# Two units at a time: each column's product in two matmuls of 384 features instead of four of 192

### What does this kernel compute?

```python
def gcn_conv(x, edge_index, W, b, n_nodes):
    ...
    norm = dinv[src] * dinv[dst]
    h = x @ W.T
    msg = h[src] * norm[:, None]
    out = jax.ops.segment_sum(msg, dst, num_segments=n_nodes)
    return out + b
...
h = jnp.maximum(_layernorm(x, axis=-1), 0.0)
x = x + gcn_conv(relu(gcn_conv(h, ..., W1, b1)), ..., W2, b2)
h = jnp.maximum(_layernorm(x, axis=-1), 0.0)
# attention, per head: ft = h @ W_fc.T, a1 and a2 = ft . attn_l, ft . attn_r
e = jax.nn.leaky_relu(a1[src] + a2[dst], negative_slope=NEG_SLOPE)
m = jax.ops.segment_max(e, dst, num_segments=n)
ee = jnp.exp(e - m[dst])
denom = jax.ops.segment_sum(ee, dst, num_segments=n)
agg = jax.ops.segment_sum((ee / denom[dst])[:, :, None] * ft[src], dst, num_segments=n)
x = x + jax.nn.relu((h @ W_res.T + agg).reshape(n, H * D))
```

### What was edited?

In the convolutions and in attention a unit's features are now split in two halves of 384 instead of four quarters of 192, and two units are worked on together: each unit of the pair owns two of the four partition groups. TensorE waits for the rows of both units, takes their columns in turn, and releases both at the end. What lay in the old order is laid in the new one: the weights' rows on loading, the copy of the shared column's part (one ScalarE copy becomes eight), its addition (sixteen VectorE adds become one), the transposes (two become four), and in attention the copies after the division (sixteen become eight). In attention the third unit's products move behind the scores of the next quad, beside the fourth's.

```diff
+                def quarter(s, half):
+                    r0 = (s % 2 * 2 + half) * UD
+                    return slice(r0, r0 + UD)
+                def block_of(par, s, half):
+                    return ps_sum[par][quarter(s, half), s // 2 * 512:s // 2 * 512 + GF]
...
-                                eng.activation(natural[:, :], ps_x[:, 0:D], ACT.Copy).then_inc(s_nat, 1)
+                                for s in range(US):
+                                    for half in range(2):
+                                        last = eng.activation(natural[quarter(s, half), s // 2 * GF:(s // 2 + 1) * GF], ps_x[s * UD:(s + 1) * UD, half * GF:(half + 1) * GF], ACT.Copy)
+                                last.then_inc(s_nat, 1)
...
-                                    for s in range(units_of(j)):
-                                        eng.wait_ge(hot_ready[s // 2], q + 1)
-                                        eng.wait_ge(rows_in[s], q * (16 * CPU) + 16 * CPU)
-                                        for c in range(CPU):
-                                            last = add(par, s, hots[s // 2][:, (s % 2) * CPU + c, :], ring[:, s * CPU + c, :])
-                                        last.then_inc(unit_done[s], 1)
+                                    for pair in range(units_of(j) // 2):
+                                        both = (2 * pair, 2 * pair + 1)
+                                        eng.wait_ge(hot_ready[pair], q + 1)
+                                        for s in both:
+                                            eng.wait_ge(rows_in[s], q * (16 * CPU) + 16 * CPU)
+                                        for c in range(CPU - 1):
+                                            for s in both:
+                                                add(par, s, c)
+                                        for s in both:
+                                            add(par, s, CPU - 1).then_inc(unit_done[s], 1)
...
-                                for s in range(units_of(j)):
-                                    for g in range(US):
-                                        block_ = block_of(par, s, g)
-                                        last = eng.tensor_tensor(block_, block_, natural[s * UD:(s + 1) * UD, g * GB:(g + 1) * GB], ALU.add)
-                                last.then_inc(s_used, 1)
+                                sums = sums_of(par)
+                                eng.tensor_tensor(sums, sums, natural[:, :].rearrange("p (b c) -> p b c", b=2), ALU.add).then_inc(s_used, 1)
...
-                                for b in range(2):
-                                    last = eng.transpose(turned(j)[:, :, b * 2 * UD:(b + 1) * 2 * UD].rearrange("p k (s d) -> p s k d", d=UD),
-                                                         ps_sum[par][:, b * 512:b * 512 + 2 * GB].rearrange("p (s k d) -> p s k d", s=2, d=UD))
+                                for odd in range(2):
+                                    for to in range(2):
+                                        last = eng.transpose(turned(j).rearrange("p k (b s d) -> p b k s d", b=2, d=UD)[to * PH:(to + 1) * PH, :, :, odd, :],
+                                                             sums[odd * PH:(odd + 1) * PH, :, to * GB:(to + 1) * GB].rearrange("p b (k d) -> p b k d", d=UD))
...
-                        for g in range(US):
-                            for s in range(US):
-                                c0 = g // 2 * 512 + g % 2 * GN
-                                last = eng.activation(ps_n[s * UD:(s + 1) * UD, c0:c0 + GN], o[g * UD:(g + 1) * UD, s, :], ACT.Copy)
+                        for s in range(US):
+                            for half in range(2):
+                                last = eng.activation(ps_n[s * UD:(s + 1) * UD, half * 512:half * 512 + GN], o[quarter(s, half), s // 2, :], ACT.Copy)
...
+                            def products(b, of, c, at):
+                                x0 = b * RB + at * FROW
+                                for half in range(2):
+                                    last = eng.matmul(acc_of(of, half), hot_f[:, c, of * UD:(of + 1) * UD], ring[:, x0 + half * GW:x0 + (half + 1) * GW],
+                                                      start=False, stop=True, skip_group_check=True)
+                                return last
+                            def units(b, some):
+                                for s in some:
+                                    eng.wait_ge(scaled[s], q + 1)
+                                for c in range(CPU - 1):
+                                    for s in some:
+                                        products(b, s, c, s * CPU + c)
+                                for s in some:
+                                    products(b, s, CPU - 1, s * CPU + CPU - 1).then_inc(used[s], 1)
                             def first_products(b):
-                                for s in range(min(2, early_of(j))):
-                                    unit(b, s)
-                            def next_products(b):
-                                for s in range(2, early_of(j)):
-                                    unit(b, s)
+                                units(b, range(nu // 2))
...
-                            if early_of(j) > 2:
-                                by_parity(eng, eng.snap(q % 2), next_products)
                             scores_of_terms(q + 1)
                             by_parity(eng, eng.snap(q % 2), other_products)
```

More of the change, by code:

```diff
@@ L55 @@
 GB = D // US
+GF = D // 2
 LU = -(-LAST // UD)
@@ L64 @@
 FROW = H * FH + H
-HG = H // US
+HF = H // 2
 FAR = float(1 << 60)
@@ L258, in _ @@
                     for g in range(US):
-                        eng.dma_start(weights1[g * UD:(g + 1) * UD, :, :], w1t[g * GB:(g + 1) * GB, :].rearrange("(b i) n -> i b n", i=UD)).then_inc(s_w[0], 16)
+                        f0 = g % 2 * GF + g // 2 * GB
+                        eng.dma_start(weights1[g * UD:(g + 1) * UD, :, :], w1t[f0:f0 + GB, :].rearrange("(b i) n -> i b n", i=UD)).then_inc(s_w[0], 16)
                     eng.wait_ge(u_packed, 1)
@@ L697, in units_of, with sums_of @@
                     return LU if isinstance(j, int) and j == NT - 1 else US
-                def block_of(par, s, g):
-                    c0 = (s // 2) * 512 + (s % 2) * GB
-                    return ps_sum[par][g * UD:(g + 1) * UD, c0:c0 + GB]
+                def quarter(s, half):
[3 more added lines that the diff above has]
+                    return ps_sum[par][quarter(s, half), s // 2 * 512:s // 2 * 512 + GF]
+                def sums_of(par):
+                    return ps_sum[par][:, :].rearrange("p (b c) -> p b c", b=2)[:, :, 0:GF]
                 with nc.Block() as block:
@@ L735, in _ @@
                                 eng.wait_ge(s_tr, g + 2)
-                                eng.dma_start(weights[1][g * UD:(g + 1) * UD, :, :], w2t[g * GB:(g + 1) * GB, :].rearrange("(b i) n -> i b n", i=UD)).then_inc(s_w[1], 16)
+                                f0 = g % 2 * GF + g // 2 * GB
+                                eng.dma_start(weights[1][g * UD:(g + 1) * UD, :, :], w2t[f0:f0 + GB, :].rearrange("(b i) n -> i b n", i=UD)).then_inc(s_w[1], 16)
                             eng.dma_start(biases[1][:, :], b2.rearrange("(a n) -> a n", a=1).to_broadcast([P, D])).then_inc(s_w[1], 16)
@@ L902, in weigh, with add @@
                             last.then_inc(s_y, 1)
-                        def add(par, s, hot, rows, start=False):
-                            for g in range(US):
-                                last = eng.matmul(block_of(par, s, g), hot, rows[:, g * GB:(g + 1) * GB], start=start, stop=True, skip_group_check=True)
+                        def add(par, s, c):
+                            for half in range(2):
+                                last = eng.matmul(block_of(par, s, half), hots[s // 2][:, s % 2 * CPU + c, :], ring[:, s * CPU + c, half * GF:(half + 1) * GF],
+                                                  start=False, stop=True, skip_group_check=True)
                             return last
@@ L1039, in gnn_kernel @@
             RB = QC * FROW
-            PR = H // US
-            GW = PR * FH
-            GN = PR * DH
+            GW = HF * FH
+            GN = HF * DH
             ring = sb(st, "ring", [P, 2 * RB])
@@ L1058, in gnn_kernel @@
             lift = sb(st, "lift", [UH, UD])
-            lifts = sb(st, "lifts", [P, US * PR])
+            lifts = sb(st, "lifts", [P, 2 * HF])
             first_of = sb(st, "first_of", [P, US, UH], BF16)
-            head_of = sb(st, "head_of", [UH, US, US, PR])
+            head_of = sb(st, "head_of", [UH, US, 2, HF])
             ident_b = sb(st, "ident_b", [P, P], BF16)
             nil = sb(st, "nil", [P, 2], BF16)
-            rden = sb(st, "rden", [P, US, PR])
-            o = sb(st, "o_g", [P, US, GN])
+            rden = sb(st, "rden", [P, 2, HF])
+            o = sb(st, "o_g", [P, 2, GN])
             turned = sb(st, "turned_g", [P, D])
```

(56 more changed lines are left out.)

### What did one profiled run look like?

The page is one execution under the profiler, slowest core; times in us unless marked ns, Lnnn a source line. Parts: engine busy times, 40 slices in busy tenths (PEclk is TensorE's granted clock), DMA queues, the critical chain, the costliest instruction groups (busy, mean ns, idle before and its releaser), DMA issues. The chain is left out here.

```text
span 2352.2 us, 43432 instructions
## 1 busy us (share of the span) xinstructions
PE 1688.2 (72%) x13383; PEld 970.3 (41%) x13384; DVE 1093.6 (46%) x1947; ACT 760.0 (32%) x2383; POOL 1241.2 (53%) x1297
## 2 busy tenths in 40 slices
PE   6367788787888577877877858882676676667765
PEld 4134444444444334444443434451344444444444
DVE  7423334333334143444443434341666666666667
ACT  6400011100111011111111111121566666666766
POOL 2356566565664455555554545415555555556551
PEclk9968788988888878788878878786777877887878
DMA  7778878777786677777777767637688888888883
GB/s 217 276 258 288 291 259 270 265 268 265 262 270 206 207 255 262 247 261 256 250 259 256 231 231 242 234 105 268 214 267 268 267 272 268 268 265 267 268 267 104
DMA packets 139994, 585.27 MB, mean 249 GB/s; under 512 B 30615, under 2 KB 32751, under 8 KB 139945
## 3 DMA queue, kind: packets, MB, share of 16 engines
q0 software_dynamic: 100272, 497.49, 64.2%
q1 hardware_dynamic: 32563, 67.72, 8.7%
q10 hardware_dynamic: 7110, 19.43, 2.2%
HBM read 534.42 MB, written 50.12 MB: 249 GB/s over the span
## 5 line engine op out<-in xcount | busy, mean ns | idle before, releaser
L708 POOL DMA_INDIRECT ring_c<-table,slot_c x834 | 803.0, 963 | 657.4 <-issue 225.4
L1204 POOL DMA_INDIRECT ring<-table,slot x417 | 412.9, 990 | 296.7 <-issue 101.7
L1455 PE MATMUL ps_acc<-ring,hot_f 128*32 128x195 f32 x3136 | 270.4, 385 | 193.2 <-issue 145.9
L958 DVE TENSOR_TENSOR hots<-iota,units 128x256 f32<-128x256 bf16 x102 | 43.1, 424 | 534.5 <-remote 139.8
L1349 ACT ACTIVATE ring<-ring,weight x1152 | 279.0, 335 | 0.6
L1455 PEld LDWEIGHTS ps_acc<-ring,hot_f 128*32 128x32 f32 x3136 | 142.6, 124 | 317.1 <-issue 232.7
L1621 DVE TENSOR_TENSOR ring<-ring,ps_w 128x3120 f32 x72 | 242.6, 3397 | 15.4 <-issue 10.2
L901 PE MATMUL ps_yb<-weights,sum_tb 128*128 128x512 f32 (+1 forms) x576 | 218.5, 540 | 27.8 <-issue 26.5
L901 PE MATMUL ps_ya<-weights,sum_ta 128*128 128x512 f32 (+1 forms) x576 | 196.0, 497 | 0.0
L906 PE MATMUL ps_sum0a<-ring_c,hots 128*32 128x192 f32 x1600 | 134.1, 360 | 72.7 <-issue 63.0
L906 PE MATMUL ps_sum1a<-ring_c,hots 128*32 128x192 f32 x1536 | 135.1, 363 | 69.0 <-issue 68.8
(11 more groups left out here) (296 smaller groups left out, 2083.7 us busy)
## 6 DMA issues: line engine op xcount, KB each, us to landing
ring_c<-table,slot_c POOLq DMA_INDIRECT x834
table<-weights SPq DMA_DIRECT2D x25, 396.0 KB
table<-nodes SPq DMA_DIRECT2D x25, 384.0 KB
table<-nodes ACTq DMA_DIRECT2D x25, 384.0 KB
turned_table<-weights SPq DMA_DIRECT2D x25, 384.0 KB
nodes<-in_x ACTq DMA_DIRECT2D x24, 384.0 KB
turned_g<-turned_table SPq DMA_DIRECT2D x24, 384.0 KB
out_x<-nodes SPq DMA_DIRECT2D x24, 384.0 KB
```

Of the source, the lines that this page charges most:

```text
L708: eng.indirect_dma_start(out=ring[:, t * QH + k, :], out_offset=None, in_=table, in_offset=bass.IndirectOffsetOnAxis(ap=slot[t][:, k:k + 1 ...
L958: eng.tensor_tensor(hots[k][:, :, :].rearrange("p (s c) d -> p s c d", c=CPU), iota0[:, :].unsqueeze(1).unsqueeze(2).to_broadcast([P, 2, C ...
L1204: eng.indirect_dma_start(out=ring[:, b * RB + at * FROW:b * RB + (at + 1) * FROW], out_offset=None, in_=table3, in_offset=bass.IndirectOff ...
L1455: last = eng.matmul(acc_of(s, g), hot_f[:, c, s * UD:(s + 1) * UD], ring[:, x0 + g * GW:x0 + (g + 1) * GW], start=False, stop=True, skip_g ...
```

### How fast was the old version?

| | |
|---|---|
| timed runs, median (lowest to highest) | 1828.44 us (1825.75 to 1831.21) |
| profiled execution, span | 2352.2 us, 43432 instructions |
| busy PE, PE weight loads | 1688.2 us (72%), 970.3 us (41%) |
| busy VectorE, ScalarE, GpSimd | 1093.6, 760.0, 1241.2 us |
| DMA | 585.27 MB, mean 249 GB/s over the span |
| L906 matmuls of the convolutions | 6272 records, 351 to 363 ns each, 520 us busy |
| L1455 matmuls of attention | 3136 records, 385 ns each, 270.4 us busy |
| L1315 copies of 32x192 in attention | 384, 324 ns each, 124.5 us busy |

### What was expected?

The prediction took the gathering of table rows, not the products, to bound the kernel. Its terms, -5 us at the three drains and +3 us of bubbles, summed to near 0: 1,826 us, 8 in 10 between 1,793 and 1,857.

### What happened to the run time?

Change in run time: +8.8%.

| | before | after |
|---|---|---|
| timed runs, median (lowest to highest) | 1829.33 us (1825.75 to 1831.21) | 1987.15 us (1983.05 to 1997.73) |
| ratio, 95% interval | | 1.0878 (1.0843 to 1.0912) |
| profiled execution, span | 2352.2 us | 1981.1 us |
| instructions in the trace | 43432 | 32724 |

The change makes the kernel 158 us slower. The two spans point the other way and must not be compared: the profiled execution of before is 524 us over its timed runs, that of after is one of its timed runs. The six kernels of the experiments, one of them with as many instructions as before, have spans within 6 us of their timed medians, so their traces stand in for the parts that they leave as before.

A forecast was written before the change was run, and what follows sets the result against it.

The forecast's parts named there:

- The first step that failed: Convolution tiles: VectorE's fewer adds and extra transposes, ScalarE's eight copies, together 1 to 2 us less, beside the next gathers.
- the 2 that were forecast: Attention: sixteen copies of a tile become eight, about 2 us less of ScalarE, but behind its 11.62 us scaling.
- The second step that failed: Ring columns come free only with the partner unit's, 1.5 to 3.4 us later; +3 us of bubbles in the sum.
- the strongest case of slower: Second convolution and attention: later release runs DMA queues dry, 0.6 us a quad over 49 quads, 1,857 us; slower 0.31.
- The columns set TensorE's pace: TensorE's products: half as many matmuls with twice the columns cost the same if columns set the pace; taken as 0.
- the forecast's 330 GB/s: Gathers: DMA rate at a full busy share, about 330 GB/s, so the page's 585.27 MB need about 1,770 us.
- The profiled span fell, as forecast: Traced execution: halving TensorE's matmul records cuts the span by 100 us or more; timed runs lack most of that wait.

### Why was the prediction wrong?

The change made the kernel 158 us slower, from 1829.33 to 1987.15 us, where no change was forecast (1,826 us, 8 in 10 between 1,793 and 1,857). The main cause: GpSimd issues all gathers at 1.25 us a column with next to nothing to spare (with the convolutions as before, their 834 gathers take 1,087 us from first to last, and the pace alone makes 1,043), and the change delays, on TensorE, the moment at which ring columns are free again. From first to last the convolutions' gathers took 89 us longer and attention's 58: 147 of the 158. Three edits did this, each measured alone in the kernel before: the order and release in pairs in attention cost 55 us, ScalarE's copy cut in eight 51 us, the order and release in pairs in the convolutions 37 us, 144 of the 158 together.

**The first step that failed: ScalarE's and VectorE's work per tile of a convolution was netted as one sum, 1 to 2 us less, "in a tail that runs beside the next tile's gathers".** VectorE saved 3.8 us a tile (6.07 us of adds became 0.96, 1.05 of transposes 2.36). No run shows that this gave anything: in the convolutions of the kernel after, TensorE has no wait that ended with VectorE, and putting 3.7 us of adds back there, together with the single copy, still made the kernel 55 us faster. ScalarE's added 3.1 us (the prediction had about 2.2) are on the path, in the second convolution. The chain there, in a timeline of the kernel after (start, us, engine, work, [idle before and what ended it]):

```profile
955.57 2.79 PE L918 MATMUL ps_sum1b<-ring_c,hots 128*32 128x384 f32 x32 [0.23 <-DMA ring_c<-table,slot_c]
956.15 0.94 POOL L716 DMA_INDIRECT ring_c<-table,slot_c  x1 [5.34 <-PE ps_sum1b L918]
...
959.68 1.51 PE L890 MATMUL ps_yb<-weights 128*128 128x132 f32 x12
...
962.08 3.91 ACT L833 ACTIVATE naturalb<-ps_xb 32x384 f32<-32x384 f32 x8
...
966.01 0.49 ACT L811 ACTIVATE weights<-ps_yb 128x384 f32<-128x384 f32 x1
...
966.45 0.18 ACT L813 ACTIVATE a<-ps_yb 128x6 f32 x1
...
966.69 1.54 PE L900 MATMUL ps_yb<-ident,weights 128*128 128x128 f32 x6 [5.49 <-ACT a L813]
...
968.25 8.78 PE L913 MATMUL ps_yb<-weights,sum_tb 128*128 128x512 f32 x24
...
976.97 2.79 PE L918 MATMUL ps_sum0b<-ring_c,hots 128*32 128x384 f32 x32
...
980.57 0.94 POOL L716 DMA_INDIRECT ring_c<-table,slot_c  x1 [2.80 <-PE ps_sum0b L918]
```

In the second convolution TensorE also computes a finished tile's features for attention (959.68). Their result is read by ScalarE, which first makes its eight copies (962.08, 3.91 us); only behind them come the reads (L811 to L813) that TensorE's transposes wait for, 5.49 us. Behind those stand the 8.78 us of matmuls by the layer's weights and then the next products, and GpSimd waits 2.80 us for them. With the old single copy, from the kernel with attention alone changed, the same chain reads:

```profile
899.47 0.81 ACT L823 ACTIVATE naturalb<-ps_xb 128x768 f32<-128x768 f32 x1 [1.67 <-PE ps_xb L926]
...
901.00 1.05 PE L889 MATMUL ps_yb<-ident,weights 128*128 128x128 f32 x6 [0.22 <-ACT a L805]
...
910.12 2.81 PE L907 MATMUL ps_sum1b<-ring_c,hots 128*32 128x192 f32 x64
```

TensorE's wait for this read totals 96.2 us after, 7.0 us here. The weights' matmuls behind the wait are slower too, 8.78 us for 8.01, as the granted clock is lower there (last section). Putting one copy back into the changed kernel gave back 55 us; cutting it in eight in the old one cost 51 us. In attention the copies after the division fell by 1.3 us a tile (124.5 to 92.8 us in all) for the 2 that were forecast; no run shows what that gave.

For the price of the copies the Trainium skill, Perfetto Trace Analysis, section Optimizing Scalar/DVE Operations, says that each ScalarE or VectorE instruction carries a data-access overhead, and that larger ones can improve throughput where the engine is saturated. The trace agrees that small ones cost, but a cost per instruction is not all of it. A copy of 32x384 takes 0.49 us, as long as one of 128x384 on the same engine (L811 above), and one of 128x768 takes 0.81. By these rows a second 384 elements cost 0.32 us and an instruction by itself 0.17 (an estimate): seven more instructions make 1.2 of the 3.1 us, the rest is that a copy of 32 partitions takes the time of 128. It matters here on an engine that is 44% busy, because TensorE waits behind the copies.

**The second step that failed, and the larger: the later release of a unit's ring columns, with its partner's, was priced at +3 us in the sum, and at 0.6 us a quad in the second convolution and attention for the strongest case of slower, 1,857 us.** It is right as a mechanism and was named, but it measured 37 us in the convolutions (0.8 us for each of their 49 quads; with the pairs alone GpSimd waits for TensorE 15 us in the first convolution and 31 in the second) and 55 us in attention (2.2 us for each of 25), 92 us in all. What it does is hold GpSimd back. That the DMA queues then have less to do, as the prediction had it, is seen too: over the second convolution their share is 0.97 with the convolutions as before (700 to 1180 us) and 0.88 in the kernel after (700 to 1260). The loop in attention was not written out. In the kernel after it stands in the timeline over two quads, as the ring is two quads deep:

```profile
1523.09 4.35 PE L1470 MATMUL ps_acc<-ring,hot_f 128*32 128x390 f32 x32 [3.46 <-DVE ring L1633]
...
1528.25 0.94 POOL L1222 DMA_INDIRECT ring<-table,slot  x1 [2.23 <-PE ps_acc L1470]
...
1554.74 0.26 DVE L1544 COPY terms<-ring 128x192 f32 x1 [4.17 <-DMA ring<-table,slot]
...
1572.22 5.38 PE L1470 MATMUL ps_acc<-ring,hot_f 128*32 128x390 f32 x32 [3.72 <-DVE ring L1633]
...
1578.41 0.94 POOL L1222 DMA_INDIRECT ring<-table,slot  x1 [4.75 <-PE ps_acc L1470]
```

From the first gather of a quad to the landing of its last is 26.5 us; 17.5 us later VectorE has scaled two of its units; their products take 5.4 us, at a granted clock of 0.52; 0.8 us later GpSimd starts again. That is 50.2 us for two quads, 25 each, over GpSimd's 21.3; over the whole stage it is 598 us for 417 gathers, 24 a quad. In the old order the first unit's columns are free sooner. First the start of VectorE's scaling in the kernel after, then the old order in the kernel with the convolutions alone changed:

```profile
1516.11 3.40 DVE L1633 TENSOR_TENSOR ring<-ring,ps_w 128x3120 f32 x1
```

```profile
1616.83 3.40 DVE L1636 TENSOR_TENSOR ring<-ring,ps_w 128x3120 f32 x1
...
1620.29 2.58 PE L1470 MATMUL ps_acc<-ring,hot_f 128*32 128x195 f32 x32 [0.20 <-DVE ring L1636]
...
1638.76 3.40 DVE L1636 TENSOR_TENSOR ring<-ring,ps_w 128x3120 f32 x1
```

In the old order the first unit is done 2.6 us after its scaling ends (1620.23 to 1622.87), in the kernel after 7.9 us (1519.51 to 1527.44, the end of the products at 1523.09 above). 5.3 us more, shared by two quads, is 2.6 us a quad, an estimate; 2.2 were measured. A quad takes 21.9 us in the old order (1616.83 to 1638.76). So the strongest case of slower had the right cause and a quarter of its size in attention.

**What held.** The columns set TensorE's pace, not the instructions: 2.79 us for a pair's 32 wide records, 2.81 for 64 narrow ones. The gathers bound the kernel, as forecast, but by GpSimd's pace of issuing and not by the bytes: the forecast's 330 GB/s came from the stretched execution, and with the convolutions as before a stretch of the second one moves 359 GB/s. The DMA share is 0.97 there, so the bytes are not far from a bound of their own, but GpSimd, which waits for TensorE only 4.4 us in those convolutions, is held by its own issuing. How little slack the gathers leave could be summed from the rows before: 17 columns at 1.25 us, 74 quads (49 in two convolutions, 25 in attention), are 1,570 us of 1,828, before the stretches ahead of, between and behind the stages in which nothing is gathered.

**What held for another reason.** The profiled span fell, as forecast, from 2352.2 to 1981.1 us. The ground given, half as many records on TensorE, is wrong: with attention's order alone changed the trace has 43444 instructions and a span of 1884.5 us, level with its timed runs. The stretched execution of before was that execution's, and its stretched timelines hid how tight GpSimd's loop is. What stretched it is not known.

### What carries over to other kernels?

Where one engine paces the kernel with hardly any slack, ask of each edit when it frees what that engine waits for. Work saved on an engine that nobody waits for earned nothing that these runs show, and a few microseconds added ahead of a release came back every round: 3.1 us of copies cost 51 us, about 2 us for each tile of the second convolution. Cutting a copy in eight to save sixteen adds moved work from an engine nobody waited for to one that somebody did. Coarser batches in a ring delay the release by the wait for the last member; price that by writing out the loop from a release to the next, and divide by the ring's depth.

### What did the runs show of the hardware?

TensorE's clock made late data later still. In the changed kernel with ScalarE's single copy put back, the first window is a pair's products in the second convolution after a wait of 5.62 us for rows, the second those of a pair right behind the weights' matmuls (stretch, length, busy us by engine, granted clock, DMA share, GB/s):

```profile
958.02:963.37 5.35, 5.35 (x33) 1.62 (x33) 0.42 (x1) 1.74 (x4) 4.13 (x5) 0.50 0.95 351
975.75:978.54 2.79, 2.78 (x33) 0.93 (x32) 2.33 (x5) 0.00 (x0) 0.33 (x1) 1.00 1.03 420
```

At 0.50, the 1.2 GHz level, the pair takes 5.35 us, at 1.00, 2.4 GHz, 2.79. Units taken one by one break up such a wait: with the convolutions as before TensorE waits for rows 106 times, 225 us in all or 2.1 us each, and in the kernel before with pairs 55 times, 249 us in all or 4.5 us each. The mean granted clock over a long stretch of the second convolution is 0.96 in the first (700 to 1180 us) and 0.92 in the second (700 to 1210). The low level is not the pairs' alone: in the kernel with attention alone changed, whose convolutions have the old order, the stretch from 896.64 to 899.20 us has 0.51. The Trainium skill, Perfetto Trace Analysis, section Matmul Optimizations, says that TensorE's power follows its use, so matmuls should run back to back in batches. The trace agrees that a batch right behind other matmuls is fast. A batch that is had by waiting for its members is not back to back with what stood before it, and the one above ran at 0.50.

The split copies cost TensorE in the same way, beside the wait for them. The windows are the weights' matmuls of one tile, then all of them between 700 and 1200 us (TensorE's columns alone: matmuls, weight loads), each first with the old single copy (attention alone changed), then with eight copies in the kernel before:

```profile
902.18:910.11 7.93, 7.93 (x24) 4.47 (x24) 4.05 (x12) 1.31 (x3) 6.03 (x7) 1.00 0.97 371
946.65:956.69 10.04, 10.04 (x28) 5.32 (x32) 3.70 (x11) 1.40 (x3) 7.57 (x8) 0.79 0.99 354
```

```profile
700.00:1200.00 500.00, 184.01 (x552) 103.06 (x552) 0.97 0.96 353
700.00:1200.00 500.00, 201.50 (x504) 106.64 (x504) 0.89 0.93 331
```

The tile with eight copies has 3.58 us of waiting for ScalarE not long before its matmuls, the other 0.22. A record takes 0.33 us with the single copy and 0.40 with the eight, so a tile's 24 records take 1.6 us longer; with the single copy put back into the changed kernel it is 0.33 again (168.02 us for 504). So part of what the copies cost is TensorE's clock; how much of the 51 us is not measured apart.
